# Attention scores of a four-layer transformer kernel: from stacked bf16 matmuls to float32 matmuls over 32-row tiles

**Profile.** The page is one execution under the profiler, slowest core; times in us unless marked ns, Lnnn a source line. Parts: engine busy times, 40 slices in busy tenths (PEclk is TensorE's granted clock), DMA queues, the critical chain, the costliest instruction groups (busy, mean ns, idle before and its releaser), DMA issues.

```text
span 345.6 us, 4735 instructions; the slowest of 8 cores (338.4 to 345.6 us)
## 1 busy us (share of the span) xinstructions
PE 240.9 (70%) x1606; PEld 143.9 (42%) x1619; DVE 148.8 (43%) x535; ACT 123.0 (36%) x254; POOL 59.2 (17%) x141
## 2 busy tenths in 40 slices
PE   3439597459988419971997877830897169869996
PEld 2315243315535218640454443420453025438885
DVE  6628314457242718338753433430932165241111
ACT  5913352305712203720175111120382118443442
POOL 7301202301013501015110401240101211010000
PEclk9999879957999958997599999975799769998999
DMA  5799401740000494004200000018000300000000
GB/s 133 88 243 316 64 0 23 85 110 0 2 0 2 58 150 54 3 0 65 104 4 0 2 0 0 2 34 151 29 3 0 43 3 3 2 0 0 2 0 16
DMA packets 13351, 15.49 MB, mean 45 GB/s; under 512 B 1528, under 2 KB 10240, under 8 KB 13200
## 3 DMA queue, kind: packets, MB, share of 16 engines
q1 hardware_dynamic: 12512, 14.08, 20.8%
q0 software_dynamic: 816, 1.12, 2.2%
HBM read 10.27 MB, written 0.13 MB: 30 GB/s over the span
## 4 chain that ended last, share of the span: by engine, by line
PE 44%; DMA 16%; DVE 15%; ACT 9%; SPq 6%; issue 5%; POOL 3%; POOLq 0%; DVEq 0%
DMA SQ<-Q 7%; PE W L1084 7%; SPq L786 6%; PE SA L1000 5%; DVE NEG L1717 5%; PE ST L1029 5%; PE ST L1206 4%; PE W L1212 4%; DMA SK<-LB 3%; ACT P L1304 3%; DMA SQ<-MT 2%; DMA SK<-K 2%; PE W L1093 2%; PE ST L1047 2%; POOL RS L1451 2%
## 5 line engine op out<-in xcount | busy, mean ns | idle before, releaser
L1000 PE MATMUL SA<-SK,SQ 126*128 126x256 bf16 (+1 forms) x192 | 45.7, 348 | 45.2 <-DMA SQ<-Q 21.7
L1304 ACT ACTIVATE P<-ST 128x512 f32<-128x512 f32 (+1 forms) x96 | 52.6, 578 | 21.3 <-PE ST L1047 12.5
L1000 PEld LDWEIGHTS SA<-SK,SQ 126*128 126x128 bf16 x192 | 18.8, 116 | 69.4 <-DMA SQ<-Q 28.2
L1717 DVE TENSOR_REDUCE NEG<-SA 128x2 f32<-128x512 f32 x48 | 29.9, 683 | 26.1 <-PE SA L1000 26.1
L1029 PE MATMUL ST<-SQ,SK 128*128 128x256 bf16 x192 | 36.9, 284 | 4.5 <-DMA SQ<-MT 3.7
L901 PE MATMUL SA<-max_pick,identb 128*128 128x512 bf16 x147 | 37.3, 380 | 0.4
L1310 ACT ACTIVATE MT<-W 128x256 bf16<-128x256 bf16 x24 | 8.7, 383 | 78.1 <-PE W L1058 78.1
L1713 DVE CUSTOM_DVE_ANT_0 HB<-SA,mask_q 128x256 f32<-128x256 f32 x64 | 23.0, 421 | 16.7 <-PE SA L1000 16.5
L1084 PE MATMUL W<-P,V 128*32 128x256 f32 (+1 forms) x384 | 25.7, 387 | 3.1 <-ACT P L1304 3.1
L1480 POOL TENSOR_SCALAR HL<-NEG 128x8 bf16<-128x8 f32 x24 | 5.7, 237 | 114.8 <-DVE NEG L1717 52.1
L1725 DVE RECIPROCAL RC<-W 128x8 f32<-128x8 f32 x24 | 5.0, 207 | 46.1 <-PE W L1067 46.1
(11 more groups left out here) (209 smaller groups left out, 360.1 us busy)
## 6 DMA issues: line engine op xcount, KB each, us to landing
EXPERT<-in_expert_mats SPq DMA_DIRECT2D x8, 512.0 KB, 7.9
SK<-K SPq DMA_DIRECT2D x31, 64.0 KB
ROW<-in_rows SPq DMA_DIRECT2D x1, 1796.0 KB
SQ<-Q SPq DMA_DIRECT2D x24, 64.0 KB
MAT<-in_mats SPq DMA_DIRECT2D x2, 512.0 KB, 11.6
MAT<-in_mats SPq DMA_DIRECT2D x1, 768.0 KB, 15.1
SQ<-Q POOLq DMA_DIRECT2D x12, 64.0 KB, 4.9
MAT<-in_mats SPq DMA_DIRECT2D x1, 704.0 KB, 11.8
```

Of the source, the lines that this page charges most:

```text
L1000: last = pe.matmul(bank[:, at:at + n_keys], sq[0:STACK_ROWS, h, qt * 128:(qt + 1) * 128], sk[0:STACK_ROWS, h, 0:n_keys], start=True, stop= ...
L1304: act.activation(P[:, *probs(st.g, st.k, 0, used)], ST[n % EXP_BANKS][:, 0:used], ACT.Exp, scale=ATTN_SCALE).then_inc(sem["prob"], 1)
L1717: ins = dve.tensor_reduce(dst, tile, AX.X, ALU.max)
```

**Starting point.**

| | before |
|---|---|
| time, median of 3 runs | 347.4 us (346.96 to 347.65) |
| span of the profiled execution, slowest core | 345.6 us |
| spans of the 8 cores in it | 338.4 to 345.6 us |
| TensorE matmuls busy | 240.9 us (70%) |
| TensorE weight loads busy | 143.9 us (42%) |
| VectorE busy | 148.8 us (43%) |
| ScalarE busy | 123.0 us (36%) |
| GpSimd busy | 59.2 us (17%) |
| moved by DMA | 15.49 MB in 13,351 packets |
| chain that ended last | TensorE 44%, DMA 16%, VectorE 15%, ScalarE 9%, DMA issue on SyncE 6% |

**Reference program.**

```python
# layers 0 and 3 (layer 3 without the mask), q, k, v: (8, 16, 256, 8)
score = einsum('bhqd,bhkd->bhqk', q, k) / sqrt(8)
score = where(mask == 0, -inf, score)              # a0, a1
ctx = einsum('bhqk,bhkd->bhqd', softmax(score), v)
# layer 1: keys beyond a length that the first row of the scores gives are cut
energy = einsum('bhsk,bhtk->bhst', Q, K)
lengths = sum(energy[:, :, 0, :] != 0, axis=-1)
energy = where(cols >= lengths, -inf, energy)
if causal: energy = where(cols[None] > cols[:, None], -inf, energy)   # a2
out = einsum('bhst,bhtk->bhsk', softmax(energy / sqrt(8)), V) * m     # a3: rows of zeros in x masked by m
# around each attention: projections, residual, layer norm; then a feed-forward, in layer 3 a mixture of 8 experts
```

**Change tried.** The scores become float32 matmuls over 32 partitions, which hold four heads of 8 dimensions. One operand is q (or k) as projected; the other is a copy of k (or q) in which only one head of the four is left and the rest is zero. Two such heads lie side by side along the free axis, so one matmul makes 512 columns: two heads for one half of the queries (or keys). The weights' columns are reordered on the host to place the heads. The one-head copies are made by VectorE or GpSimd; the maxima, the masks and the length rows are added by further matmuls over 32 rows or 128 rows into the same PSUM bank. The stacks, their fills, the three-way splits and all their DMAs are left out. In the step order the maxima of all groups are now turned right before the exponentials of their group.

```diff
-        def probs(g, pair, first, n):
-            return (g * GROUP + pair) % P_HEADS, slice(first, first + n)
+        def split_group(g, k):
+            tile, half = PAIR * (g // PAIR) + k % PAIR, g % PAIR
+            return slice(ROW_TILE * tile, ROW_TILE * (tile + 1)), slice(PAIR * half, PAIR * (half + 1)), k // PAIR
+        def by_head(bank):
+            return bank[:, :].rearrange("p (b t) -> p b t", b=PAIR)
+        def probs(g, k):
+            return by_head(P[:, (g * GROUP + k) % P_HEADS, :])
...
             @block.sync
-                def stack_dma(stack, heads_in, blocks, done):
-                    for r in blocks:
-                        sp.dma_start(stack[HD * r:HD * r + HD, :, :], heads_in).then_inc(done, 16)
...
-                def lengths(st):
-                    n = K_SET[st.attn]
-                    sp.wait_ge(sem["len_row"], st.end["len_row"])
-                    sp.dma_start(SK[n][LEN_ROW:LEN_ROW + 1, :, :], LB[:, :]).then_inc(lengths_stacked, 16)
-                def negatives(st):
-                    if st.g not in LATE_GROUPS:
-                        sp.wait_ge(sem["neg_turned"], st.end["neg_turned"])
-                        sp.dma_start(SQ[Q_SET[st.attn]][STACK_ROWS:STACK_ROWS + MAX_ROWS,
-                                                        st.g * GROUP:(st.g + 1) * GROUP, :],
-                                     MT[0:MAX_ROWS * GROUP, st.g, :]).then_inc(max_stacked[st.g], 16)
...
             @block.tensor
                 def maxima(st):
...
-                    for qt in range(QT):
-                        n_keys = (qt + 1) * 128 if st.mask == "causal" else SEQ
-                        at = qt * SEQ
-                        last = pe.matmul(bank[:, at:at + n_keys], sq[0:STACK_ROWS, h, qt * 128:(qt + 1) * 128],
-                                         sk[0:STACK_ROWS, h, 0:n_keys], start=True,
-                                         stop=st.mask != "causal", skip_group_check=True)
-                        if st.mask == "causal":
-                            last = pe.matmul(bank[:, at + n_keys - 128:at + n_keys], identb[:, :], causal_q[:, :],
-                                             start=False, stop=True, skip_group_check=True)
+                    rows, heads, qt = split_group(st.g, k)
+                    causal = st.mask == "causal"
+                    n_keys = (qt + 1) * 128 if causal else SEQ
+                    bank = by_head(SA[n % MAX_BANKS])
+                    if causal:
+                        pe.matmul(bank[:, :, n_keys - 128:n_keys], identb[:, :],
+                                  causal_q[:, :].unsqueeze(1).to_broadcast([128, PAIR, 128]),
+                                  start=True, stop=False, skip_group_check=True)
+                    last = pe.matmul(bank[:, :, 0:n_keys], q[rows, qt * 128:(qt + 1) * 128], km[rows, heads, 0:n_keys],
+                                     start=not causal, stop=not st.lengths, skip_group_check=True)
+                    if st.lengths:
+                        for b in range(PAIR):
+                            last = pe.matmul(bank[:, b, 0:n_keys], head_ones[rows, heads.start + b, 0:128],
+                                             LB[rows, 0:n_keys], start=False, stop=True, skip_group_check=True)
                     last.then_inc(tile_full, 1)
                 def exps(st):
...
                     if st.mask in (0, 1):
-                        pe.matmul(bank[:, :], identb[:, :], mask_k[:, st.mask, :, :].rearrange("p t k -> p (t k)"),
+                        pe.matmul(bank[:, :, :], identb[:, :],
+                                  mask_k[:, st.mask, kt, :].unsqueeze(1).to_broadcast([128, PAIR, SEQ]),
                                   start=True, stop=False, skip_group_check=True)
...
-                    for kt in range(QT):
-                        first = kt * 128 if st.mask == "causal" else 0
-                        at, n_q = kt * SEQ, SEQ - first
-                        last = pe.matmul(bank[:, at:at + n_q], sk[:, h, kt * 128:(kt + 1) * 128],
-                                         sq[:, h, first:SEQ], start=(kt == 0 and st.mask not in (0, 1)),
-                                         stop=not late, skip_group_check=True)
...
+                    if causal:
+                        pe.matmul(bank[:, :, first:first + 128], identb[:, :],
+                                  causal_k[:, :].unsqueeze(1).to_broadcast([128, PAIR, 128]),
+                                  start=True, stop=False, skip_group_check=True)
+                    pe.matmul(bank[:, :, first:SEQ], k[rows, kt * 128:(kt + 1) * 128], qm[rows, heads, first:SEQ],
+                              start=st.mask is None, stop=False, skip_group_check=True)
+                    if st.lengths:
+                        pe.matmul(bank[:, :, first:SEQ], LB[rows, kt * 128:(kt + 1) * 128],
+                                  head_ones[rows, heads, first:SEQ], start=False, stop=False, skip_group_check=True)
+                    if st.k == 0:
                         pe.wait_ge(sem["neg_turned"], by[f"{st.attn}n{g}"].end["neg_turned"])
...
+                    for b in range(PAIR):
+                        last = pe.matmul(bank[:, b, first:SEQ], max_pick[rows, b, :], MT[rows, g, first:SEQ],
                                          start=False, stop=True, skip_group_check=True)
                     last.then_inc(prob_full, 1)
...
             @block.scalar
-                def prepare(st):
-                    if st.set < Q_SETS:
-                        fill(SQ[st.set], q_fill)
-                    fill(SK[st.set], k_fill).then_inc(sem["prepared"], 1)
...
                 def queries(st):
-                    high_part(st, Q3[:, 0, :], "q_one")
+                    with_bias(st, Q[Q_SET[st.attn]][:, :]).then_inc(sem["q_whole"], 1)
                 def keys(st):
...
+                    with_bias(st, K[K_SET[st.attn]][:, :]).then_inc(sem["k_whole"], 1)
...
             @block.gpsimd
+                def one_head_each(out, whole, half):
+                    for head in range(PAIR * half, PAIR * (half + 1)):
+                        ins = pool.tensor_scalar(out[:, head, :], whole[:, :], tile_head[:, head:head + 1], 1.0,
+                                                 ALU.mult, ALU.mult)
+                    return ins
+                def q_mask(st):
+                    n = Q_SET[st.attn]
+                    pool.wait_ge(sem["q_whole"], by[f"{st.attn}q"].end["q_whole"])
+                    one_head_each(QM[n], Q[n], st.half).then_inc(sem["q_masked"], 1)
+                def ck_mask(st):
                     n = K_SET[st.attn]
+                    pool.wait_ge(sem["k_whole"], by[f"{st.attn}k"].end["k_whole"])
+                    one_head_each(KM[n], K[n], st.half).then_inc(sem["ck_masked"], 1)
...
             @block.vector
-                def low_parts(st, whole, rest, parts, names):
...
-                    dve.tensor_copy(parts[:, 1, :], rest).then_inc(sem[two], 1)
-                    dve.wait_ge(sem[two], st.end[two])
-                    dve.tensor_tensor(parts[:, 2, :], rest, parts[:, 1, :], ALU.subtract).then_inc(sem[three], 1)
+                def k_mask(st):
+                    n = K_SET[st.attn]
+                    dve.wait_ge(sem["k_whole"], by[f"{st.attn}k"].end["k_whole"])
+                    for head in range(PAIR * st.half, PAIR * (st.half + 1)):
+                        ins = dve.tensor_scalar(KM[n][:, head, :], K[n][:, :], tile_head[:, head:head + 1], None,
+                                                ALU.mult)
+                    ins.then_inc(sem["k_masked"], 1)
```

More of the change, by code:

```diff
@@ L31 @@
 HUGE = 3e38
-TWO_ONES = float(np.array([0x3F803F80], np.uint32).view(np.float32)[0])
 ATTN_SCALE = 1.0 / float(np.sqrt(HD))
[L36 to L40, removed]
+ROW_TILE = 32
+ROW_TILES = 128 // ROW_TILE
+TILE_HEADS = ROW_TILE // HD
+PAIR = 2
 WIDE_BANKS = 2
@@ L45 @@
 FIRST_LEAD = 8
[L46 to L52, removed]
+LEAD, VALUES_AT, ROWS_AT = 9, 1, 3
 MASKED_KEYS = "a3"
-WITH_LENGTHS = ("a2", "a3")
 Q_SETS, K_SETS = 2, 4
@@ L105 @@
     "mask_bias": [("DVE", 0.45)], "rowmask": [("DVE", 0.5)], "key_rows": [("DVE", 0.25), ("PE", 0.25), ("DVE", 0.5)],
[L106 to L108 removed]
+    "mask_keys": [("DVE", 0.7)], "mask_vals": [("DVE", 0.5)],
+    "queries": [("PE", 0.6), ("ACT", 0.4)], "keys": [("PE", 0.6), ("ACT", 0.4)],
+    "q_mask": [("POOL", 1.0)], "k_mask": [("DVE", 0.5)], "ck_mask": [("POOL", 1.0)],
     "vals": [("PE", 0.6), ("ACT", 0.4)],
[L110 to L111 removed]
+    "lengths": [("DVE", 0.2), ("PE", 0.5), ("DVE", 1.4)],
+    "maxima": [("PE", 0.4), ("DVE", 0.62)], "neg_split": [("POOL", 0.6)],
     "negatives": [("PE", 0.1), ("ACT", 0.3)],
[L113 removed]
+    "exps": [("PE", 0.5), ("ACT", 0.5)], "values": [("PE", 1.05), ("ACT", 0.35)],
     "out_rows": [("PE", 0.22), ("DVE", 0.4)],
@@ L200, in uses @@
     if kind == "mask_keys":
-        return {"keys_masked": GROUPS}, []
+        return {"keys_masked": 1}, []
+    if kind == "mask_vals":
```

(145 more changed lines are left out.)

289 lines of the change are left out of this document (105 added, 184 removed).

**Estimate beforehand.** The prediction took TensorE to bound the kernel, first waiting for the bf16 stacks in each attention, then working nearly without pause. Its terms were 347.4 - 58 - 8 + 13, about 294 us, range 272 to 320 us.

**Effect.** Change in run time: +53.8%.

The changed kernel takes 533.33 us (median of 4 runs, 531.63 to 533.76) against 347.18 us for the kernel before (346.12 to 347.65): a ratio of 1.538 (95% interval 1.529 to 1.546), taken from the executions in which neither die was granted a markedly lower clock than the other. It is 186 us slower, where 53 us less was forecast. The span of its profiled execution is 529.9 us on the slowest core, 510.0 to 529.9 us over the eight.

What follows compares the result with a forecast made beforehand.

Steps and rivals of the forecast that it cites:

- What the change removes: Six stretches from last projection to first score matmul: 80.2 us falls to about 22 us, so some 58 us go.
- The transfer of 7.95 us into the stack: First attention: its maxima waited 7.95 us for this transfer; forecast to go too, counted as 8 us.
- the price of a score product: Scores of the six attentions: a float32 product of 512 columns takes about 0.86 us, 32 of them 27.5 us per attention.
- overlap two to three times: Score products on different 32-row tiles: with this much overlap, scores cost about what they cost before the change.
- the allowance of 13 us: Added time for masks over 128 rows breaking overlap in the first three attentions, and for extra length matmuls: 13 us.
- The way to the other side: Strongest route to a slower kernel: row tiles in the scores do not overlap, about 363 us; slower given 0.07.
- no overlap at all: Scores of the six attentions: row tiles never overlap, adding 6 x 13.7 = 82 us, kernel about 363 us; slower 0.07.

**Why the prediction was wrong.**

**What the change removes was sized rightly in sum, in part by luck.** The forecast took 58 us off the stretches between projection and first score, leaving 22 us. Measured: 80.2 us became 21.7 us. But the stretch of the second attention took 4.6 us and not 1.5 us: TensorE paused 2.29 us before the first score product while GpSimd made the one-head copies. The first, third and fourth stretch were together 3.3 us shorter than forecast (2.9, 4.9 and 4.9 us, not 4, 6 and 6 us), and that made up for it. The transfer of 7.95 us into the stack in the middle of the first attention went too, and DMA fell from 16% to 1% of the chain that ended last. The score stretches grew by more than the 186 us that the kernel lost: 133.5 us became 356.4 us, and other stages, which the forecast put at no change, took another 20 us, 10.7 us of them between the second and the third attention, where the clock was granted at 0.70 instead of 1.00.

**Main cause: TensorE ran the attentions at half clock.** The step that failed is the price of a score product. The forecast took 0.43 us for a float32 product of 256 columns from the expert stage, and so 0.86 us for 512 columns. That row was read where the granted clock was full, from products over 128 rows. In the attentions of the changed kernel the granted clock was 0.50 to 0.59 of full speed on the slowest core, wherever it was recorded, that is 1.2 GHz most of the time, and a score product took 1.87 us. It was not idleness: TensorE was busy 353.2 of the 356.4 us. Two runs show that it comes with the 32-row products. The changed kernel with its score products over all 128 rows, which loses every overlap, got clocks of 0.90 to 1.00 and took 450.67 us (468.55 in a second execution) instead of 533.33. And the old kernel, with nothing changed but its bf16 score matmuls cut from 126 or 128 to 32 rows, fell to a clock of 0.50 and went from 345.86 to 435.19 us. So 32-row products alone cost 89 us, in a kernel whose scores were much lighter; neither float32 nor a new order of the work is needed for it.

The Trainium skill, page "TensorE: Matmul & The Clock Gate", Part 1, says that the clock is set by how busy the engine has been recently. Here busy time and clock part ways: 99% busy at 0.50 to 0.59 with 32 rows, 82% busy (30.2 of 36.8 us) at 1.00 in the expert stage with 128 rows. By this trace the busy share alone does not decide.

**Second cause: the row tiles overlapped in less of the work than assumed.** The forecast let products on different row tiles overlap two to three times and allowed 13 us for masks and length products. Overlap there was: in the second attention two products on different row tiles were both done after 1.87 us, the time of one. That is about what two of them cost one after the other over 128 rows at full clock (0.95 us each), so where the overlap worked it only paid for the clock. And it worked only where two stood side by side. In the causal attention each product stood alone between a 128-row causal matmul and its length matmuls, and that stage took 83.6 us against 19.1 before. With all mask, causal and length matmuls left out the kernel took 402.22 us; the first four attentions lost 111 us, of which about 55 us were those matmuls themselves (an estimate from their single rows) and the rest is put down to the overlap that they broke. Against the allowance of 13 us this term failed too: it was several times too small, part of that being the half clock at which these matmuls run too. The Trainium skill, page "TensorEngine Tiling (Array Packing)", Key Properties, says that different tiles work in parallel and that changing the tiling mode drains the engine. The trace agrees with the first in the pair done after 1.87 us. That no product overlapped in the causal attention fits the second, but the matmuls between the products there also take up all 128 rows, and no run here tells the two apart.

**The way to the other side was seen, but not its size.** It was given as "no overlap at all", at 363 us and a chance of 0.07. It held the full-clock price fixed, so the clock was missing from it. Even its own case was too cheap, apart from leaving out the 13 us for masks and length products: with no overlap and the clock at 0.90 to 1.00 the attentions made 283.4 us, 150 more than before and not 82, as the score lines were busy 203.8 us (32 products of 0.86 us for each attention were to make 165) and the lengths and maxima take more matmuls than before.

How the shares add up can only be estimated, since clock and overlap work on the same time. Halving the 353 us that TensorE was busy in the attentions gives some 180 us at full clock with the overlap as it was, 45 us more than before, against 58.5 us saved ahead of the scores. By that estimate the change would have come out near the old time, not at 294 us: the clock made the large loss, and the missing overlap and extra matmuls took the gain. Not tried: a form with 32-row tiles that keeps the clock up. Also open: whether the fall hangs on the number of rows as such, or on the tiled mode that 32-row operands put the engine in; the runs changed both together. And open is why the clock rose again on some cores: core 3 of the changed kernel got 0.70 and 0.78 in the last two attentions, where no mask or length matmul stands between the products, the slowest core 0.59 and 0.50 with the same code.

**What to carry to other kernels.**

A matmul's price belongs to the clock and the shape at which it was read. Before taking it over to products of few rows, ask whether those products will let the clock fall: here a stage could be 99% busy and granted half speed. Row tiles gave back time here only where products on different tiles followed each other directly, so lay out the order, masks included, before counting on overlap; and a wait that is saved is worth nothing if the engine behind it then works longer than the wait was (here 58.5 us of waiting saved, 222.9 us of work added).

**What the runs showed of the hardware.**

- With score products over 32 rows the granted clock fell to half while TensorE was busy 99% of the time, on the slowest core with float32 (0.50 to 0.59 in the recorded attentions) and with bf16 (0.50 in the last five). With 128 rows it was 0.90 to 1.00 for the same float32 columns.
- Two float32 products of 512 columns on different 32-row tiles took together 1.87 us at half clock, as long as one alone.
- The clock can rise in the middle of such a stretch, on one core and not on another. The last attention of the changed kernel took 43.1 us at 0.50 on its slowest core and 31.7 us at 0.78 on core 3, with the same code. Without the mask and length matmuls the eight cores' spans went from 369.0 to 400.4 us.
- A lower clock outlasts the stage that caused it: of the matmuls over 128 rows that are there to keep TensorE busy between the stages, the first two after the second attention took 1.06 us and two others, 10 us later, 0.59 us. In all they were busy 46.6 us in the changed kernel and 37.3 us before.
